# Three small reads of early inputs on ScalarE's queue in an 8-core decoder layer

**Profiler page.** One profiled execution on the slowest core, in us unless ns is written; L12 is line 12 of the kernel. 1 busy time (PEld: TensorE's weight loads), 2 busy tenths in 40 slices (PEclk: granted clock), 3 DMA queues, 4 the chain that ended last, 5 costly groups with the idle time before them and its releaser, 6 DMA issues.

```text
span 226.7 us, 4342 instructions; the slowest of 8 cores (226.0 to 226.7 us)
## 1 busy us (share of the span) xinstructions
PE 218.0 (96%) x1114; PEld 180.8 (80%) x1114; DVE 143.5 (63%) x324; ACT 121.2 (53%) x275; POOL 139.7 (62%) x148
## 2 busy tenths in 40 slices
PE   7589999999999999999999999999999999998995
PEld 6379888888886888888888888888888888775994
DVE  2575666565699685647484747474747477467572
ACT  2435866474616675757474747474747454245210
POOL 1466586767575797787878787877778734010500
PEclk9999999999999999999999999999999999999999
DMA  5944403673909150505050505050601010000002
GB/s 120 301 134 142 142 0 97 224 190 149 291 12 231 48 185 3 185 0 189 1 186 0 188 0 186 0 189 0 186 0 49 0 48 3 0 0 3 0 4 93
DMA packets 7033, 21.42 MB, mean 94 GB/s; under 512 B 1312, under 2 KB 1696, under 8 KB 6880
## 3 DMA queue, kind: packets, MB, share of 16 engines
q1 hardware_dynamic: 7008, 21.13, 29.9%
HBM read 20.61 MB, written 0.52 MB: 93 GB/s over the span
## 4 chain that ended last, share of the span: by engine, by line
PE 86%; DVE 6%; issue 2%; DMA 1%; ACT 1%; POOL 1%; DVEq 0%; ACTq 0%; POOLq 0%
PE score_ps L464 18%; PE k_ps L436 6%; PE k_ps L435 6%; PE k_ps L437 6%; PE q_ps L436 6%; PE q_ps L435 6%; PE q_ps L437 6%; PE out_ps L435 3%; PE out_ps L437 3%; PE out_ps L436 3%; PE vc_ps L436 3%; PE vc_ps L437 3%; PE vc_ps L435 3%; PE score_ps L638 2%; DMA x_rows<-in_x 1%
## 5 line engine op out<-in xcount | busy, mean ns | idle before, releaser
L357 POOL TENSOR_TENSOR w_sp<-w_raw,w_sp 128x512 fp32r<-128x512 f32 x48 | 64.1, 1340 | 8.8 <-ACT w_sp L713 7.8
L884 DVE TENSOR_REDUCE negm<-score_ps 128x1 f32<-128x512 f32 x63 | 43.1, 691 | 36.2 <-PE score_ps L464 36.2
L747 ACT ACTIVATE E<-score_ps,negm 128x512 f32<-128x512 f32 x63 | 43.2, 688 | 27.7 <-DVE negm L884 27.7
L464 PE MATMUL score_ps<-qk 128*128 128x512 f32 x189 | 48.8, 393 | 0.5 <-ACT E L747 0.5
L464 PEld LDWEIGHTS score_ps<-qk 128*128 128x128 f32 x189 | 34.2, 188 | 7.8 <-issue 1.2
L713 ACT ACTIVATE w_sp<-w_raw 128x512 fp32r<-128x512 f32 x48 | 30.0, 624 | 6.9 <-DMA w_raw<-in_wqk_first 6.1
L903 DVE SCALAR_TENSOR_TENSOR acc<-E,rz,acc 128x256 f32<-128x256 f32 x45 | 26.2, 583 | 8.2 <-DVE rz L891 8.2
L354 POOL TENSOR_TENSOR acc_sp<-acc,ones 128x256 fp32r<-128x256 f32 x15 | 9.2, 614 | 28.3 <-DVE acc L903 28.3
L435 PE MATMUL k_ps<-xT,w_sp 128*128 128x512 f32 x60 | 23.8, 396 | 0.0
L436 PE MATMUL k_ps<-xT,w_sp 128*128 128x512 f32 x60 | 23.7, 396 | 0.0
L436 PE MATMUL q_ps<-xT,w_sp 128*128 128x512 f32 x60 | 23.7, 396 | 0.0
(11 more groups left out here) (211 smaller groups left out, 422.6 us busy)
## 6 DMA issues: line engine op xcount, KB each, us to landing
w_raw<-in_wqkv SPq DMA_DIRECT2D x15, 768.0 KB, 5.6
wo_raw<-in_wo SPq DMA_DIRECT2D x16, 256.0 KB, 3.8
W_raw<-in_WT SPq DMA_DIRECT2D x1, 1024.0 KB, 8.3
xaw_raw<-in_xaw SPq DMA_DIRECT2D x1, 640.0 KB, 6.6
x_rows<-in_x SPq DMA_DIRECT2D x2, 256.0 KB, 3.3
w_raw<-in_wqk_first SPq DMA_DIRECT2D x1, 512.0 KB, 6.9
x_rows<-in_x SPq DMA_DIRECT2D x1, 512.0 KB, 7.6
BT_raw<-in_BT SPq DMA_DIRECT2D x1, 512.0 KB, 5.9
```

The source lines that it names most:

```text
L357: return nc.gpsimd.tensor_tensor(dst, src, hi.bitcast(fp32), ALU.subtract)
L464: return nc.tensor.matmul(score_bank(h, t)[:, :], qk[:, h % 2, 0, fq, t * P:(t + 1) * P], qk[:, h % 2, 1, fk, :], start=start, stop=stop)
L747: nc.scalar.activation(E[:, h % 2, t], score_bank(h, t)[:, :], ACT.Exp, bias=negm[:, h % 2, t:t + 1], accum_out=zsum[:, h % 2, t:t + 1])\
L884: nc.vector.tensor_reduce(negm[:, h % 2, t:t + 1], score_bank(h, t)[:, :], AX.X, ALU.max, negate=True).then_inc(max_ready, 1)
```

**Old kernel.**

| what | before |
|---|---|
| time, median of 3 runs | 228.19 us (227.98 to 228.31) |
| the profiled execution | 228.25 us |
| its span, slowest core | 226.7 us (cores 226.0 to 226.7) |
| TensorE matmul busy | 218.0 us (96%) |
| VectorE, ScalarE, GpSimd busy | 143.5, 121.2, 139.7 us |
| chain that ended last, TensorE's share | 86% |
| first weights, issue to landing | 6.9 us for 512 KB |
| token tiles 0 and 1, issue to landing | 3.3 us for 256 KB each |

**Computes.**

```python
x = x + attn(layernorm(x), w_qkv, w_o)       # softmax(q k^T / sqrt(128)); values = einsum('bhqk,bhkd->bhkd', probs, v)
x = x + memory_read(layernorm(x), ctx, mask)
x = x + ffn(layernorm(x))                    # x W^T + bias + top-2 of 16 rank-16 experts
# x: (4, 512, 512); w_qkv: (512, 3*16*128); w_o: (2048, 512)
```

**Patch.** ScalarE's program begins with three DMA issues. Each reads the first two fp32 values (8 bytes) of every partition's run of one input: the query and key weights of head 0, the second half of the tokens, and the value weights of head 0. They go to a new tile of 128x3x2 that nothing reads. SyncE waits for their semaphore at the end. The loads themselves stay as they are.

```diff
+        touched = sb("touched", [P, 3, 2])
...
+        first_touched = sem("first_touched")
...
             for i, (t, columns, _) in enumerate(Y_PIECES):
                 sp.wait_ge(y_ready, i + 1)
                 sp.dma_start(out[t * P:(t + 1) * P, columns], y_out[:, t, columns]).then_inc(stored, 16)
+            sp.wait_ge(first_touched, 16 * 3)
             sp.wait_ge(stored, 16 * len(Y_PIECES))
...
         @block.scalar
         def _(act):
 
+            for i, src in enumerate((A_wqk_first.rearrange("p c k d -> p (c k d)"),
+                                     A_x[OWN:SQ, :].rearrange("(p t) d -> p (t d)", t=NT - NTO),
+                                     A_wv_first.rearrange("p k d -> p (k d)"))):
+                act.dma_start(touched[:, i], src[:, 0:2]).then_inc(first_touched, 16)
             act.wait_ge(ones_ready, 1)
             nc.scalar.activation(warm[:, :], ones[:, 0:1].bitcast(fp32), ACT.Exp)
```

**Outcome.** About level: a run takes 0.18% less time than it did.

| what | before | after |
|---|---|---|
| time, median of 12 runs each | 228.23 us (227.98 to 228.49) | 227.91 us (227.58 to 228.20) |
| ratio after to before | | 0.9982, 95% interval 0.9974 to 0.9989 |
| the profiled execution | 228.25 us | 228.20 us |
| spans of its cores | 226.0 to 226.7 us | 225.4 to 226.7 us |

The two profiled executions differ less than the medians do: the one after, at 228.20 us, was the longest of its twelve. The mean over their eight cores tells more: 226.31 us before, 226.00 us after.

What follows compares the result with a forecast made beforehand. The prediction took the first 16 us, hanging on the first weights, as all that could move the end. A gain of at most 0.7 us less 0.2 us for the reads left 0.5 us: 228.2 to 227.7 us, range 226.9 to 228.8.

Steps and rivals of the forecast that it cites:

- Faster by over 0.2%: Whole kernel: the outcome given chance 0.43, against 0.34 for within 0.2% and 0.23 for slower.
- the gain forecast at the start: Before the second copy of transposed tiles: earlier weights let it begin near 9.2 instead of 9.95 us, at most 0.7 us.
- TensorE works without a gap after the start: Everything behind the first 16 us: TensorE has no gaps there, so only those 16 us can move the end.
- The first weights wait in a trough of the DMA: Between first tiles and query weights: DMA nearly stops, 82 GB/s in two half microseconds; early reads may overlap this, gaining at most 0.7 us.
- The 1.2 us put on the trough: DMA between the first tiles and the query weights: estimated loss of some 1.2 us, by which the weights might come earlier.
- the first access to an input: Assumed cause of the near stop of the DMA before the query weights, put at some 1.2 us; tiny early reads may overlap it.
- The start hangs on the first weights: First 16 us: the whole chain waits for the query weights, which ScalarE took at 8.91 us, before the first transposed tile.
- The reads cost 0.2 us: DMA at the start: the tiny reads take engine time from the tiles and the weights, estimated at 0.2 us.
- the rival that was named: DMA at the start: tiny reads stall token tiles, pushing tiles and weights back some 0.8 us, to 229.0 us; slower had chance 0.23.
- The sum: Whole kernel: at most 0.7 us gained at the second copy, less 0.2 us for the reads, leaves 0.5 us.

**Why the prediction gave the right time for the wrong reason.**

The main cause of the gain is the layout of on-chip memory. The change declares a 24-byte tile ahead of the weights, which moves every later tile by 32 bytes per partition. The split weights of attention and its queries and keys had started 32 bytes past a multiple of 64 and now start at one, and TensorE's products with them follow each other faster. From the first copy of a transposed tile to the end, the kernel takes 216.8 us in place of 217.4 us, in the mean of the cores. With that tile alone, unused and with no reads, the kernel took 228.06 us against 228.67 us on the same chip (ratio 0.9962, interval 0.9936 to 0.9988), with 216.9 us for that stretch. With the reads alone and nothing moved, the stretch was 217.5 us and the time 229.26 us.

- **The time.** 227.7 us was forecast, in a range of 226.9 to 228.8; 227.91 us was measured, less than before by 0.14% (the medians) or 0.18% (the ratio 0.9982). Faster by over 0.2%, the outcome that was given the highest chance, was narrowly missed. That the figure came out near is luck: the gain forecast at the start did not come, and one that was not in the sum did.
- **TensorE works without a gap after the start, so that only the first 16 us can move the end.** This step failed, and it hid the cause. TensorE is busy without a gap, but what it does in each of its products is not fixed: 54 back-to-back steps between products of 256 columns at the start took 118.2 ns each before and 115.9 ns after, at the same granted clock of 1.0, and the stretch from the first to the last of 63 row maxima shrank from 170.2 to 169.7 us in the mean of the cores. In the heads the steps of most groups became 0.1 to 2.7 ns shorter (the output weights' products of 512 columns, 234.7 to 232.1 ns; the keys', 233.4 to 233.3); in the feed-forward part those that stream its weights in pieces of 256 columns became 3 to 5 ns longer. My sum of these differences over the 1114 matmuls is some 0.65 us, an estimate that leaves out the steps between groups; the stretch behind the first copy became 0.56 us shorter. I read the diff for its instructions and passed over the line that declares a tile.
- **The first weights wait in a trough of the DMA that the reads would fill, for a gain of up to 0.7 us.** This failed too. With the change, the weights came at 8.63 us in the mean of the cores where they had come at 8.38, and the slowest core still had a half microsecond at 74 GB/s. On the slowest core they landed 6.9 us after their issue in both, though with the change a small read of the same input had landed at 4.3 us, 4.6 us ahead of them. From 4.5 to 7.5 us the DMA of a core moved 218 GB/s before and 174 GB/s with the change, so the trough was not filled; over eight profiled kernels this was 190 to 222 GB/s in four without reads and 159 to 194 in four with them. The 1.2 us put on the trough was more than its two half microseconds at 82 GB/s give: against the 344 GB/s behind them they lose 0.8 us, and 1.1 us with the one at 98 GB/s ahead of them. That the trough comes from the first access to an input is not borne out; what makes it stays open.
- **The start hangs on the first weights.** This held. In the kernel before, in the changed one and in three others at the full clock, the weights were taken at 8.38 to 9.24 us and the first copy began 0.53 to 0.54 us behind them each time.
- **The reads cost 0.2 us.** The sign is right, and the size too small. Over the profiled executions the first weights came at 8.38, 8.44, 8.44 and 8.66 us in four kernels without reads, and at 8.63, 8.87, 9.24 and 8.99 us in four with three or six of them: 8.48 against 8.93, a cost of some 0.45 us, where the mean of one execution is uncertain by 0.1 to 0.3 us. On one chip, over 11 and 23 executions, the mean span of the cores was 0.3 us longer with three reads alone than before (227.07 against 226.73 us). The sign of the rival that was named, reads that push the loads back, is thus what the reads did, at less than its 0.8 us. The first token tile was taken at 4.0 to 4.3 us without and 4.2 to 4.4 us with reads. With six such reads and no tile moved the kernel was 0.48% slower than the kernel before (interval 0.22 to 0.73%); with three and no tile moved it took 229.26 us against 228.67, which its interval leaves open. The Trainium skill, in "DMA: Bandwidth & Descriptors", section Specifications, says that a transfer wants at least 512 bytes for full rate; the trace agrees in that, from 1 to 11 us on the slowest core, the small reads' queue took 2.4% of the DMA engines' time for 3 KB, while the loads took 75.2% for 2.26 MB.
- **The sum.** The stretch behind the first copy is 0.56 us shorter (217.39 to 216.83) and the first copy 0.25 us later (8.92 to 9.17): together 0.31 us less in the mean span, 226.31 to 226.00, and the medians of the time say 0.32 us.

What in the memory makes the difference is not settled. The Trainium skill, in "SBUF — State Buffer", section "Door 1: The DMA port swizzle", describes lines of 16 bytes in that memory; by that alone, starts at 32 and at 64 bytes would be equal, as both are multiples of 16. The measurement decides against that for this case: the first products of attention took 118.2 ns with their weights 32 bytes past a multiple of 64, 115.9 ns at a multiple, and again 118.1 ns when all was moved by 64 bytes. Nor is a multiple of 64 enough: the feed-forward products in pieces of 256 columns took 113.3 ns with their weights at 173888, 118.3 ns at 173920 and 120.0 ns at 173952, the first and last of which are multiples of 64. In both groups the fastest of the three starts is 64 bytes past a multiple of 128, but products of 512 columns with the same feed-forward weights took 233.3, 232.3 and 229.9 ns at the same three starts and were fastest at the last. With three placements, and all tiles moved together, no rule is shown. Which of the moved tiles makes the 0.56 us, the weights, the queries and keys, or a smaller one, was not tried.

**What to carry to other kernels.**

Read every new declaration in a diff as a move of all that is declared behind it, and compare the pace of untouched instructions before crediting the new ones; one kernel with the tile alone and one with the tile declared last separate the two. Where TensorE is the bound, try other starts for its operands, in steps of 32 bytes, and time the whole kernel: it costs a few bytes, and one move can speed up one group of products and slow down another, as it did here. A small read ahead of a load is a transfer like any other at a busy start, and whether it prepares anything must be seen in the landing of the load.

**What had not been expected of the hardware.**

TensorE's first fp32 products of attention, of 256 columns each, follow each other 2.3 ns (2%) closer (118.2 to 115.9 ns) when the tiles behind the new one, the weights among them, lie 32 bytes higher, and products that stream the feed-forward weights 5 ns (4%) farther apart (113.3 to 118.3 ns). The instructions, their order and the granted clock of 1.0 are the same. The small reads, 8 bytes per partition, needed 3.2, 4.3 and 7.1 us to land on the slowest core, the last of them about as long as the 512 KB of weights.
